# A graph kernel's edge tables built from 16-bit codes, with a repeat check over 4 neighbours instead of 12

## The chip, the cores and the metric

The kernel runs on one core of one Trainium2 chip. The metric is the device time of one execution in microseconds (us), the median of three runs. Below, TensorE is PE, VectorE is DVE, ScalarE is ACT, GpSimd is POOL and SyncE is SP.

## The reference

A graph of 12500 nodes with 64 features and 212500 directed edges, sorted by destination (`argsort(dst)`), each node having a loop edge too. Three sums over the edges are computed, with small dense layers and row normalisations around them:

```python
deg  = segment_sum(1, dst) + 1              # the reference adds one more loop edge
norm = rsqrt(deg)[src] * rsqrt(deg)[dst]
gcn  = lambda h, W, b: segment_sum((h @ W)[src] * norm, dst) + b
x = layernorm(x + softmax(gcn(concat(elu(gcn(x[:, :32], ..)), elu(gcn(x[:, 32:], ..))), W_fuse, b_fuse)))
z = segment_sum(mlp3(x[src]), dst)
x = layernorm(x + mlp3(concat(x, z)))
```

## The kernel before

The stages run one after the other, with a barrier of all engines between them: `prepare` (tables of the edges, degrees of the nodes), `normalise`, the writing of a table of scaled features, the first edge sum (which also writes count matrices to HBM), two dense stages and two more edge sums that read those matrices back. Only `prepare`, and one scale of an activation in the first edge sum (L1140), are touched by the change.

`prepare` cuts the destinations into windows of 4 nodes. A window is one partition; 128 windows are a group, and 25 groups are worked in 5 chunks of 5 groups (`GC = 5`, so a chunk is N = 640 elements wide in every partition). For a chunk c:

- *find rows*: for each group, how many of the 1664 rows of 128 sorted edges begin below the window's first node. One group of five is counted by DVE (L495), four by ACT with a Sign pass each (L397). `locate_rows` (L501, L503) turns the counts into row numbers.
- *gather*: POOL issues five indirect DMAs (L383) that fetch two neighbouring rows of edges, 256 sources and 256 destinations, into each window's partition.
- *relate* (ACT, L410 and L412): two passes per group over the 256 destinations, one squared (how far off the window), one scaled by 128.
- *make codes* (DVE, L511 to L522): six operations put source and destination into one float code per edge, with a penalty for edges outside the window, and fold the two rows into one by a minimum.
- *turn* (PE, L452): five transposes of 128x128 put windows along the free dimension, in PSUM tile `ps_key`.
- *split codes* (DVE, L546 to L571): from PSUM to int32, then masks and shifts into `loT` (source within its block of 128), `blockT` (the block), `signT` (which half and which node of a pair) and four `masks` that PE sums into degrees (L463).
- *compare codes* (DVE, L531 and L536): ACT makes int32 codes (L420), DVE takes their low halves, and each edge is compared with its next 12 neighbours (`REACH = 12`). ACT sums the hits (L424). Too many repeats in one partition raise `flag`, and the kernel takes its general path in place of the fast one.

Each engine works in the order in which the code is written. DVE goes through `make_codes(c)`, `place_tiles` (only at c = 1), DVE's own count for chunk c + 2, `split_codes(c)`, `locate_rows(c + 2)`, `compare_codes(c)`. ACT goes through `to_ints(c)`, the four Sign passes of chunk c + 2, `relate(c + 1)`, `count_same(c)`. The loads of the weights and of the features `X` are on SP's queue (L351 to L356), behind a wait for the gather of chunk 1. After the last chunk DVE copies the window degrees (L630), takes the largest features (L634), puts the degrees in order and works out the flag (L638 to L656).

Of the kernel before, what the change touches and what calls it, by code (L numbers as in the profile page):

```python
# [35 lines left out]
P = 128  # L36
NODES = 12500
EDGES = 212500
F = 64
# [12 lines left out]
BYTE = 256  # L52
PAD_DST = 16383
# [18 lines left out]
REACH = 12  # L72

NEAR = MAXCOUNT - (P - 1 - MAXCOUNT) // REACH
EXP1 = 1 << 23
FAR = float(1 << 22)

UNIT = 9
MIDDLE = (WN - 1) / 2
# [95 lines left out]
def build(nc, a, out):  # L175
    with ExitStack() as ctx:
# [89 lines left out]
        less = sb("less", [P, 3, GROUPS], F32)  # L266
        trash = sb("trash", [P, 1], F32)

        def prepare():
# [17 lines left out]
            code_i = scratch(12 * TILES, N, I32).rearrange("p (g e) -> p g e", g=GC)  # L287
            low_half = scratch(12 * TILES, N, F32).bitcast(mybir.dt.uint16) \
                .rearrange("p (g e h) -> p g e h", g=GC, h=2)[:, :, :, 0]
            at = 12 * TILES + 4 * N  # L290
# [3 lines left out]
            spare = Hf[:, 36:36 + 4 * N // F, :].rearrange("p a b -> p (a b)")  # L294
            rels = [t.rearrange("p (g r e) -> p g r e", g=GC, r=2)
                    for t in (scratch(at, 2 * N, F32), spare[:, 0:2 * N])]
            pens = [t.rearrange("p (g r e) -> p g r e", g=GC, r=2)
                    for t in (scratch(at + 8 * N, 2 * N, F32), spare[:, 2 * N:4 * N])]
            low_i = scratch(at + 16 * N, 2 * N, I32).rearrange("p (g r e) -> p g r e", g=GC, r=2)
# [12 lines left out]
            code_16 = parts[:, REACH * N:(REACH + 1) * N].bitcast(mybir.dt.uint16) \  # L312
                .rearrange("p (g e) -> p g e", g=GC)
            with nc.psum_tensor("ps_key", [P, 2, 2, 512], F32) as ps_key, \
# [5 lines left out]
                    nc.sbuf_tensor("win_deg", [P, GROUPS * WN], BF16) as win_deg, \  # L320
                    nc.sbuf_tensor("ones_16", [P, 2], BF16) as ones_16, \
                    nc.sbuf_tensor("pairs", [P, GROUPS // GC], F32) as pairs, \
                    nc.sbuf_tensor("bad", [P, 5], F32) as bad, nc.sbuf_tensor("sums", [1, 6], F32) as sums, \
# [6 lines left out]
                ints_made, code_i_read = sem("ints_made"), sem("code_i_read")  # L330
                gathered = [sem(f"gathered{c}") for c in range(CHUNKS)]
                codes_made, turned, codes_read = sem("codes_made"), sem("turned"), sem("codes_read")
# [7 lines left out]
                with nc.Block() as block:  # L340
# [49 lines left out]
                    def _(act):  # L390
# [10 lines left out]
                        def relate(c):  # L401

                            dst = got[c % 2][:, :, 1:4:2, :]
                            rel, pen = rels[c % 2], pens[c % 2]
                            act.wait_ge(gathered[c], 16 * GC)
                            if c >= 2:
                                act.wait_ge(codes_made, c - 1)
                            for g in range(GC):
                                n = GC * c + g
                                nc.scalar.activation(pen[:, g, :, :], dst[:, g, :, :], ACT.Square,  # L410
                                                     bias=less[:, 1, n:n + 1])
                                last = nc.scalar.activation(rel[:, g, :, :], dst[:, g, :, :], ACT.Identity,  # L412
                                                            scale=float(P), bias=less[:, 2, n:n + 1])
                            last.then_inc(rel_made, 1)

                        def to_ints(c):
                            act.wait_ge(codes_made, c + 1)
                            if c:
                                act.wait_ge(code_i_read, c)
                            nc.scalar.activation(code_i, code[:, c % 2, :, :], ACT.Copy).then_inc(ints_made, 1)  # L420
# [9 lines left out]
                        for c in range(CHUNKS):  # L430
                            to_ints(c)
                            if c + 2 < CHUNKS:
                                find_rows(c + 2)
# [5 lines left out]
                    def _(pe):  # L439
# [6 lines left out]
                        for c in range(CHUNKS):  # L446

                            pe.wait_ge(codes_made, c + 1)
                            if c >= 2:
                                pe.wait_ge(codes_read, c - 1)  # L450
# [28 lines left out]
                    def _(dve):  # L479
# [3 lines left out]
                        nc.vector.tensor_scalar(less[:, 1, :], base_i, -1.0, -MIDDLE, ALU.mult, ALU.add)  # L483
                        nc.vector.tensor_scalar(less[:, 2, :], base_i, -float(P), -MIDDLE * P, ALU.mult, ALU.add)

# [20 lines left out]
                        def make_codes(c):  # L506

                            src = got[c % 2][:, :, 0:4:2, :]
                            rel, pen = rels[c % 2], pens[c % 2]
# [3 lines left out]
                            chain.link(nc.vector.tensor_scalar(pen[:, :, :, :], pen[:, :, :, :], MIDDLE * MIDDLE, FAR,  # L513
                                                               ALU.is_gt, ALU.mult))
                            chain.link(nc.vector.tensor_tensor(rel[:, :, :, :], rel[:, :, :, :], pen[:, :, :, :],
                                                               ALU.add))
                            chain.link(nc.vector.scalar_tensor_tensor(rel[:, :, :, :], low_i, -(WN - 1.0),
                                                                      rel[:, :, :, :], ALU.mult, ALU.add))
                            chain.link(nc.vector.scalar_tensor_tensor(rel[:, :, :, :], src, float(WN),
                                                                      rel[:, :, :, :], ALU.mult, ALU.add))  # L520

                            nc.vector.tensor_tensor(code[:, c % 2, :, :], rel[:, :, 0, :], rel[:, :, 1, :],  # L522
                                                    ALU.min).then_inc(codes_made, 1)
                            dve.wait_ge(codes_made, c + 1)

                        def compare_codes(c):
# [4 lines left out]
                            nc.vector.tensor_copy(code_16, low_half).then_inc(code_i_read, 1)  # L531
                            dve.wait_ge(code_i_read, c + 1)
                            if c:
                                dve.wait_ge(same_read, c)
                            for t in range(REACH):
                                last = nc.vector.tensor_tensor(same[:, t, :, 0:P - 1 - t],  # L536
                                                               code_16[:, :, 0:P - 1 - t],
                                                               code_16[:, :, t + 1:P], ALU.is_equal)
                            last.then_inc(same_made, 1)

                        def split_codes(c):
                            to = slice(N * c, N * c + N)
                            dve.wait_ge(turned, c + 1)
                            ci = low_i.rearrange("p g r e -> p (g r e)")
                            for h, n in ((0, 4), (1, GC - 4)):
                                last = nc.vector.tensor_scalar(ci[:, 4 * P * h:4 * P * h + n * P],  # L546
                                                               ps_key[:, c % 2, h, 0:n * P], MIDDLE * P, None,
                                                               ALU.add)
                            last.then_inc(codes_read, 1)
                            dve.wait_ge(codes_read, c + 1)  # L550
                            cj = ci[:, N:2 * N]
                            ci = ci[:, 0:N]
                            chain.link(nc.vector.tensor_scalar(cj, ci, 127, None, ALU.bitwise_and))
                            if c < TABLE // N:
                                chain.link(nc.vector.tensor_copy(loT[:, to], cj))
                            chain.link(nc.vector.tensor_scalar(cj, ci, 7, None, ALU.logical_shift_right))
                            chain.link(nc.vector.tensor_scalar(ci, cj, -1 - (P * WN - WN), None, ALU.bitwise_and))
# [5 lines left out]
                            dve.wait_ge(masks_made, c + 1)  # L563
                            if c == TABLE // N:
                                return
                            chain.link(nc.vector.tensor_scalar(ci, cj, 2, None, ALU.logical_shift_right))
                            chain.link(nc.vector.tensor_scalar(blockT[:, to], ci, 255.0, None, ALU.min))
                            chain.link(nc.vector.tensor_scalar(ci, cj, 1, None, ALU.bitwise_and))
                            chain.link(nc.vector.tensor_scalar(cj, cj, 2, None, ALU.bitwise_and))
                            chain.link(nc.vector.tensor_scalar(ci, ci, BYTE - 1.0, 1.0, ALU.mult, ALU.add))  # L570
                            chain.link(nc.vector.scalar_tensor_tensor(signT[:, to], cj, -1.0, ci, ALU.add,  # L571
                                                                      ALU.mult))
# [57 lines left out]
                        nc.vector.tensor_copy(win_deg[:, :], ps_win[:, 0:GROUPS * WN]).then_inc(win_ready, 1)  # L630

                        dve.wait_ge(x_loaded, 16)
                        for u in range(UNITS):
# [13 lines left out]
                        nc.vector.tensor_scalar(bad[:, 1:2], bad[:, 3:4], NEAR - 0.5, None,  # L647
                                                ALU.is_gt).then_inc(bad_made, 1)
# [309 lines left out]
        def first_sum(parts):  # L958
# [8 lines left out]
            with nc.psum_tensor("ps_cnt", [P, RING, DUO, 256], F32) as ps_cnt, \  # L967
# [57 lines left out]
                with nc.Block() as block:  # L1025
# [83 lines left out]
                    def _(act):  # L1109
# [16 lines left out]
                        def expand(j, what):  # L1126
# [11 lines left out]
                            else:  # L1138
# [3 lines left out]
                                                            scale=2.0 * d - 1.0)  # L1142
# [761 lines left out]
```

## Time and profile before

| what | value |
|---|---|
| median of 3 runs | 2219.96 us (2218.79 to 2220.53) |
| profiled execution | 2217.56 us, its span 2215.7 us |
| DVE busy, whole span | 1260.2 us (57%) |
| PE busy, whole span | 1913.4 us (86%) |
| end of the five chunks (L630 starts) | 145.98 us |
| first operation of the first edge sum on DVE | 182.72 us |

The span runs from the first to the last instruction; 1.9 us of the profiled execution lie around it. The times of a timeline are counted from the span's start, and the duration printed for an instruction overlaps the next one's start a little, so the distance from start to start is what an operation takes of its engine's time.

### The profile page before, as it was taken

How to read it: one execution, taken by the hardware profiler on the slowest of the kernel's cores; microseconds unless marked ns; L12 is line 12 of the kernel's file. 1: busy time of each engine (PE TensorE's matmuls, PEld its weight loads, DVE VectorE, ACT ScalarE, POOL GpSimd, SP SyncE). 2: the span in 40 equal slices, each digit the busy share in tenths (PEclk: the TensorE clock that was granted, in tenths of full speed). 3: DMA queues.
4: the chain of work that ended last, by engine and by line, in shares of the span. 5: the costliest groups of instructions: out<-in, count | busy, mean ns of one | idle time of the engine just before them, and what ended most of it. 6: DMA issues, size and time to landing. Idle time of an engine off the chain costs nothing. (4 is left out here: it accounts for less than half of the span.)

```text
span 2215.7 us, 42908 instructions
## 1 busy us (share of the span) xinstructions
PE 1913.4 (86%) x17527; PEld 1683.7 (76%) x17527; DVE 1260.2 (57%) x2340; ACT 951.7 (43%) x1936; POOL 1244.8 (56%) x1007
## 2 busy tenths in 40 slices
PE   0005999999999999898899999995988999999997
PEld 0004888888888888776799889894677999999965
DVE  6988999999999998464233543435530010101048
ACT  5736999999999999563000000001320000000043
POOL 3214888778878778110476666662106666666610
PEclk9999999999999999997999999997989999999998
DMA  3303554555454544203787778770057877778502
GB/s 104 104 1 137 200 202 192 198 197 196 190 194 188 193 187 188 119 0 149 293 307 307 282 285 308 266 308 10 0 237 267 305 307 296 286 301 304 207 15 46
DMA packets 70775, 436.29 MB, mean 197 GB/s; under 512 B 32195, under 2 KB 36280, under 8 KB 55480
## 3 DMA queue, kind: packets, MB, share of 16 engines
q1 hardware_dynamic: 35992, 387.08, 44.3%
q0 software_dynamic: 31568, 36.89, 6.3%
q10 hardware_dynamic: 3024, 9.64, 1.1%
q8 instruction: 137, 2.24, 0.4%
q14 instruction: 54, 0.44, 0.1%
HBM read 292.25 MB, written 141.28 MB: 196 GB/s over the span
## 5 line engine op out<-in xcount | busy, mean ns | idle before, releaser
L908 POOL DMA_INDIRECT rows<-table_dram,row_idx x924 | 1169.3, 1265 | 577.2 <-issue 239.7
L1309 PE MATMUL ps_sum<-region,HL 128*128 128x256 fp8e4 x7840 | 902.0, 274 | 5.0 <-DVE HL L794 5.0
L1309 PEld LDWEIGHTS ps_sum<-region,HL 128*128 128x128 f16 x7840 | 766.0, 99 | 94.0 <-DVE HL L794 5.2
L1161 ACT ACTIVATE region<-ps_cnt 128x392 uint16<-128x392 f32 x1280 | 615.3, 515 | 66.8 <-PE ps_cnt L1199 55.0
L1178 PE MATMUL ps_out<-region,HL 128*128 128x256 fp8e4 x3920 | 640.9, 272 | 1.4 <-ACT sums_t L1115 1.4
L1199 PE MATMUL ps_cnt<-hot_k,hot_l 128*128 128x196 bf16 x2560 | 574.0, 250 | 51.4 <-DVE hot_k L1061 51.4
L1178 PEld LDWEIGHTS ps_out<-region,HL 128*128 128x128 f16 x3920 | 364.0, 98 | 30.0 <-issue 1.9
L1336 ACT ACTIVATE sums_t<-ps_sum 128x256 f32<-128x256 f32 x80 | 30.6, 382 | 787.1 <-PE ps_sum L1309 742.8
L916 DVE TENSOR_TENSOR hot_g<-rel,iota_k 128x512 f16<-128x512 f16 x231 | 96.9, 422 | 443.8 <-PE ps_g L946 442.4
L1199 PEld LDWEIGHTS ps_cnt<-hot_k,hot_l 128*128 128x128 bf16 x2560 | 253.9, 100 | 80.9 <-ACT region L1161 49.7
L1061 DVE TENSOR_TENSOR hot_k<-hot_b,weight 128x1600 bf16<-128x1600 bf16 x320 | 301.3, 981 | 0.0
L1049 DVE TENSOR_TENSOR hot_b<-block,iota_k 128x800 bf16<-128x800 f16 x320 | 181.3, 567 | 58.4 <-ACT weight L1140 58.4
L1072 DVE TENSOR_TENSOR hot_l<-soft,iota_k 128x2048 bf16<-128x2048 f16 x160 | 194.6, 1216 | 0.0
L946 PE MATMUL ps_g<-hot_g,rows 128*128 128x128 f16 (+7 forms) x1116 | 94.7, 212 | 11.1 <-DVE hot_g L916 10.8
L822 DVE COPY Hf<-ps_node 128x128 f32<-128x128 f32 x49 | 14.3, 291 | 136.1 <-PE ps_node L954 136.1
L954 PE MATMUL ps_node<-merge,sums_t 128*128 128x64 f32 x588 | 83.7, 268 | 8.5 <-ACT sums_t L1336 7.4
L946 PEld LDWEIGHTS ps_g<-hot_g,rows 128*128 128x128 f16 x1116 | 76.0, 98 | 16.9 <-issue 11.9
L845 DVE TENSOR_TENSOR soft<-Hf,ps_node 128x128 f32<-128x128 f32 x49 | 14.0, 287 | 128.7 <-PE ps_node L954 128.4
L954 PEld LDWEIGHTS ps_node<-merge,sums_t 128*128 128x128 f32 x588 | 77.3, 193 | 11.2 <-ACT sums_t L1336 8.2
L835 ACT ACTIVATE soft<-soft 128x128 f32<-128x128 f32 x49 | 15.2, 309 | 133.7 <-DVE soft L851 133.7
L383 POOL DMA_INDIRECT region<-edge_rows_in,row_of x25 | 27.9, 1116 | 70.1 <-DVE row_of L503 64.0
L452 PE MATMUL ps_key<-ident,Hf 128*128 128x128 f32 x25 | 6.6, 432 | 67.1 <-DVE Hf L522 67.1
(201 smaller groups left out, 1407.7 us busy)
## 6 DMA issues: line engine op xcount, KB each, us to landing
region<-counts_dram SPq DMA_DIRECT2D x78, 3136.0 KB
counts_dram<-region SPq DMA_DIRECT2D x40, 3136.0 KB, 10.7
rows<-table_dram,row_idx POOLq DMA_INDIRECT x924
table_dram<-HL ACTq DMA_DIRECT2D x21, 448.0 KB, 15.2
out_dram<-X SPq DMA_DIRECT2D x13, 224.0 KB
region<-row_first_in SPq DMA_DIRECT2D x1, 832.0 KB, 4.9
region<-edge_rows_in,row_of POOLq DMA_INDIRECT x25, 3.7
region<-edge_rows_in SPq DMA_DIRECT2D x1, 309.0 KB
```

The source lines that it names most:

```text
L908: nc.gpsimd.indirect_dma_start(out=rows[:, TB * k + i, :], out_offset=None, in_=self.table, in_offset=bass.IndirectOffsetOnAxis(ap=row_idx ...
L916: nc.vector.tensor_tensor(hot_g[:, n % self.HOTS, :, :].rearrange("p t (s q) -> p t s q", q=WIDE), rel_4[:, TB * n:TB * n + TB, :].unsquee ...
L946: mm = nc.tensor.matmul(self.bank(b)[:, lo - BANK * b:up - BANK * b], rows[:, TB * k + i, :], hot_g[:, n % self.HOTS, i, lo - at:up - at], ...
L954: mm = nc.tensor.matmul(to[:, F * c:F * c + F], sums_t[:, P * c:P * c + P], merge[:, :], start=True, stop=True)
L1049: nc.vector.tensor_tensor(hot_b[:, at, :, :].rearrange("p w (s q) -> p w s q", q=WIDE), block_4[:, b, PART * part:PART * part + PART, :].u ...
L1061: nc.vector.tensor_tensor(hot_k[:, part_slot(j, part), :, :, :].rearrange("p w d (s q) -> p w d s q", q=WIDE), hot_b[:, part % (BATCH // P ...
L1072: nc.vector.tensor_tensor(hot_l[:, n % 2, :, :].rearrange("p w (s q) -> p w s q", q=WIDE), lo_4[:, b, own, :].unsqueeze(2).broadcast_to((P ...
L1161: nc.scalar.activation(duo_out(buffer(j), d), duo_in(d), ACT.Copy).then_inc(evicted, 1)
L1178: mm = nc.tensor.matmul(ps_out[:, 0:DP], HL[:, h, :], counts8[buffer(j)][:, h, :], start=h == 0, stop=h == NB - 1, skip_group_check=True)
L1199: mm = nc.tensor.matmul(ps_cnt[:, d % RING, k % DUO, 0:KEYS], hot_l[:, k // BATCH % 2, k % BATCH, :], hot_k[:, part_slot(j, k // PART), k ...
L1309: mm = nc.tensor.matmul(ps_sum[:, t % 2, 0:DP], HL[:, h, :], counts8[t % 3][:, h, :], start=h == 0, stop=h == NB - 1)
L1336: nc.scalar.activation(sums_t[:, e % 3, :], what, ACT.Copy, scale=unit).then_inc(copied, 1)
```

## The change

The code of an edge becomes 16 bits: the place in its window (0 to 3) in the upper 2 bits, the source (below 2^14) in the lower 14. ACT makes `(dst - first node) * 2^14` in one pass per group; DVE adds the source and takes the minimum of both rows and of 65535 as unsigned numbers, so that edges outside the window (negative, or 4 and more) become 65535. ACT writes both the 16-bit codes for the repeat check (`to_ints`) and, from PSUM, the 16-bit turned codes (`to_keys`), which were DVE's L546. The tables follow by masks and shifts on 16-bit data; `signT` is put together as the bits of a bf16 number. The four masks become "below the next place" instead of "equal to the place", and the degrees follow by subtraction. Repeats are looked for among 4 neighbours, with a lower limit, and a largest degree above 64 raises the flag as well.

```diff
+LIGHT = (127 - 8) << 7
...
-REACH = 12
-NEAR = MAXCOUNT - (P - 1 - MAXCOUNT) // REACH
+MAXDEG = 64
+REACH = 4
+NEAR = MAXCOUNT - 1 - (MAXDEG - 2 - (MAXCOUNT - 1)) // REACH
+STEP = 1 << 14
+NO_CODE = float((1 << 16) - 1)
...
                         def relate(c):
-                                nc.scalar.activation(pen[:, g, :, :], dst[:, g, :, :], ACT.Square,
-                                                     bias=less[:, 1, n:n + 1])
-                                last = nc.scalar.activation(rel[:, g, :, :], dst[:, g, :, :], ACT.Identity,
-                                                            scale=float(P), bias=less[:, 2, n:n + 1])
+                                last = nc.scalar.activation(rels[c % 2][:, g, :, :], dst[:, g, :, :], ACT.Identity,
+                                                            scale=float(STEP), bias=less[:, 1, n:n + 1])
...
+                        def to_keys(c):
+                            act.wait_ge(turned, c + 1)
+                            if c >= 2:
+                                act.wait_ge(keys_read, c - 1)
+                            nc.scalar.activation(key_16[c % 2],
+                                                 ps_key[:, c % 2, :, :].rearrange("p a b -> p (a b)")[:, 0:N],
+                                                 ACT.Copy).then_inc(keys_made, 1)
...
                         for c in range(CHUNKS):
                             to_ints(c)
+                            to_keys(c)
                             if c + 2 < CHUNKS:
                                 find_rows(c + 2)
...
                         def make_codes(c):
-                            chain.link(nc.vector.tensor_scalar(low_i, src, 127, None, ALU.bitwise_and))
...
+                            chain.link(nc.vector.tensor_tensor(fold_i, rels[c % 2][:, :, :, :], src, ALU.add))
+                            fold_u = fold_i.bitcast(U32)
+                            nc.vector.scalar_tensor_tensor(code[:, c % 2, :, :], fold_u[:, :, 0, :], NO_CODE,
+                                                           fold_u[:, :, 1, :], ALU.min,
+                                                           ALU.min).then_inc(codes_made, 1)
...
                         def compare_codes(c):
-                            nc.vector.tensor_copy(code_16, low_half).then_inc(code_i_read, 1)
+                            chain.link(nc.vector.tensor_scalar(next_16, code_16, NO_CODE - 1, None, ALU.min))
...
                         def split_codes(c):
+                            dve.wait_ge(keys_made, c + 1)
                             for k in range(WN):
-                                last = nc.vector.tensor_scalar(masks[:, k, :], ci, float(k), None, ALU.is_equal)
+                                last = nc.vector.tensor_scalar(masks[:, k, :], key,
+                                                               min(float(STEP * (k + 1)), NO_CODE), None, ALU.is_lt)
                             last.then_inc(masks_made, 1)
                             if c == TABLE // N:
                                 return
+                            chain.link(nc.vector.tensor_scalar(one, key, 127, None, ALU.bitwise_and))
+                            chain.link(nc.vector.tensor_scalar(two, key, 7, 127, ALU.logical_shift_right,
+                                                               ALU.bitwise_and))
+                            nc.vector.tensor_copy(loT[:, to], one)
+                            chain.link(nc.vector.tensor_copy(blockT[:, to], two))
+                            chain.link(nc.vector.tensor_scalar(one, key, 4, STEP >> 4, ALU.logical_shift_right,
+                                                               ALU.bitwise_and))
+                            chain.link(nc.vector.tensor_scalar(two, key, 2 * STEP, LIGHT, ALU.bitwise_and,
+                                                               ALU.bitwise_or))
+                            nc.vector.tensor_tensor(signT[:, to].bitcast(U16), one, two,
+                                                    ALU.bitwise_or).then_inc(keys_read, 1)
...
+                        chain.link(nc.vector.tensor_copy(run_16[:, :, :], run_deg))
+                        nc.vector.tensor_copy(own_deg[:, :, 0:1], run_16[:, :, 0:1])
+                        nc.vector.tensor_tensor(own_deg[:, :, 1:WN], run_16[:, :, 1:WN], run_16[:, :, 0:WN - 1],
+                                                ALU.subtract).then_inc(win_ready, 1)
...
+                        chain.link(nc.vector.tensor_scalar(bad[:, 3:4], bad[:, 3:4], NEAR - 0.5, None, ALU.is_gt))
+                        chain.link(nc.vector.tensor_reduce(bad[:, 5:6], deg[:, :], AX, ALU.max))
+                        nc.vector.scalar_tensor_tensor(bad[:, 1:2], bad[:, 5:6], MAXDEG + 0.5, bad[:, 3:4], ALU.is_gt,
+                                                       ALU.add).then_inc(bad_made, 1)
...
-                                                            scale=2.0 * d - 1.0)
+                                                            scale=BYTE * (1.0 - 2.0 * d))
```

In the rows of the program's order below, `region` is the scratch memory in which most tables of this stage lie, `Hf` the float codes, and `HL` the 16-bit codes and the hits.

DVE, first chunk, from the gathered edges to the first mask, before:

```order
L511 TENSOR_SCALAR region<-region 128x1280 [waits gathered0]
L513 TENSOR_SCALAR region<-region 128x1280 [waits rel_made,step_p]
L515 TENSOR_TENSOR region<-region 128x1280 [waits step_p]
L517 SCALAR_TENSOR_TENSOR region<-region 128x1280 [waits step_p]
L519 SCALAR_TENSOR_TENSOR region<-region 128x1280 [waits step_p]
L522 TENSOR_TENSOR Hf<-region 128x640 [waits step_p]
L495 TENSOR_SCALAR region,rows_below<-region,first 128x1664 [waits codes_made]
L546 TENSOR_SCALAR region<-ps_key 128x512 [waits turned,step_p]
L546 TENSOR_SCALAR region<-ps_key 128x128
L553 TENSOR_SCALAR region<-region 128x640 [waits codes_read]
```

DVE at the same place and on to the chunk's last table, after the change:

```order
L516 TENSOR_TENSOR region<-region 128x1280 [waits rel_made,gathered0]
L518 SCALAR_TENSOR_TENSOR Hf<-region 128x640 [waits step_p]
L500 TENSOR_SCALAR region,rows_below<-region,first 128x1664 [waits codes_made]
L544 TENSOR_SCALAR region<-region 128x640 [waits keys_made,step_p]
L544 TENSOR_SCALAR region<-region 128x640 x3
L549 TENSOR_SCALAR region<-region 128x640
L550 TENSOR_SCALAR region<-region 128x640 [waits step_p]
L552 CAST loT<-region 128x640 [waits step_p]
L553 CAST blockT<-region 128x640
L554 TENSOR_SCALAR region<-region 128x640 [waits step_p]
L556 TENSOR_SCALAR region<-region 128x640 [waits step_p]
L558 TENSOR_TENSOR signT<-region 128x640 [waits step_p]
```

Six operations became two, the reads of PSUM are gone from DVE, and where DVE waited for PE (`turned`) it now waits for ACT (`keys_made`).

ACT from the codes of the first chunk on, before:

```order
L420 ACTIVATE region<-Hf 128x640 [waits codes_made]
L397 ACTIVATE region,rows_below<-region,less 128x1664
L397 ACTIVATE region,rows_below<-region,less 128x1664 [waits signs_summed] x3
L410 ACTIVATE Hf<-region,less 128x256 [waits gathered1,signs_summed]
L412 ACTIVATE Hf<-region,less 128x256
```

And after the change:

```order
L417 ACTIVATE HL<-Hf 128x640 [waits codes_made]
L423 ACTIVATE region<-ps_key 128x640 [waits turned]
L397 ACTIVATE region,rows_below<-region,less 128x1664
L397 ACTIVATE region,rows_below<-region,less 128x1664 [waits signs_summed] x3
L409 ACTIVATE Hf<-region,less 128x256 [waits gathered1,signs_summed]
```

The four Sign passes (L397), whose counts DVE waits for in `locate_rows`, now stand behind an operation that waits for PE's transposes.

## Rows read from the trace of the kernel before

**Rows 1.** Page, busy tenths in 40 slices of 55.4 us.
```profile
DVE  6988999999999998464233543435530010101048
```
**Rows 2.** Waits of DVE from 34 to 146 us (in total, times, longest).
```profile
DVE region L546 <- PE ps_key L452: 3.4, 2, 1.9
```
**Rows 3.** Timeline of DVE: start, busy us, line, shapes, [idle before].
```profile
26.04 4.63 DVE L584 TENSOR_SCALAR region<-Hf 128x128 bf16<-128x128 int32 x16
...
33.70 0.82 DVE L511 TENSOR_SCALAR region<-region 128x1280 int32<-128x1280 int32 x1
...
38.47 1.49 DVE L519 SCALAR_TENSOR_TENSOR region<-region 128x1280 f32<-128x1280 int32 x1
39.99 0.82 DVE L522 TENSOR_TENSOR Hf<-region 128x640 f32<-128x640 f32 x1
40.85 1.95 DVE L495 TENSOR_SCALAR_CACHE_REDUCE region<-region,first 128x1664 bf16<-128x1664 f32 x1
...
44.29 0.49 DVE L555 CAST loT<-region 128x640 uint8<-128x640 int32 x1
...
45.88 1.70 DVE L561 TENSOR_SCALAR region<-region 128x640 bf16<-128x640 int32 x4
...
51.11 0.17 DVE L501 TENSOR_SCALAR rows_below<-rows_below 128x4 f32<-128x4 f32 x1
...
51.92 4.72 DVE L536 TENSOR_TENSOR HL<-HL 128x635 bf16<-128x635 uint16 x12
56.56 0.82 DVE L511 TENSOR_SCALAR region<-region 128x1280 int32<-128x1280 int32 x1
...
63.71 0.48 DVE L608 CAST row_idx<-ps_tile 128x309 uint32<-128x309 f32 x1
...
66.98 1.95 DVE L495 TENSOR_SCALAR_CACHE_REDUCE region<-region,first 128x1664 bf16<-128x1664 f32 x1
...
145.98 0.25 DVE L630 CAST win_deg<-ps_win 128x100 bf16<-128x100 f32 x1
```
**Rows 4.** Timeline of DVE, fourth chunk: the first read of the transposed codes.
```profile
114.52 0.89 DVE L546 TENSOR_SCALAR region<-ps_key 128x512 int32<-128x512 f32 x2 [1.86 <-PE ps_key L452]
```
**Rows 5.** Page, costliest groups: count, then busy us, mean ns of one.
```profile
L1161 ACT ACTIVATE region<-ps_cnt 128x392 uint16<-128x392 f32 x1280 | 615.3, 515 | 66.8 <-PE ps_cnt L1199 55.0
...
L1336 ACT ACTIVATE sums_t<-ps_sum 128x256 f32<-128x256 f32 x80 | 30.6, 382 | 787.1 <-PE ps_sum L1309 742.8
...
L1061 DVE TENSOR_TENSOR hot_k<-hot_b,weight 128x1600 bf16<-128x1600 bf16 x320 | 301.3, 981 | 0.0
```
**Rows 6.** Timeline of ACT, first chunk: the first Sign pass, the first two of relate.
```profile
41.50 1.67 ACT L397 ACTIVATE region<-region,less 128x1664 bf16<-128x1664 f32 x1
...
48.71 0.51 ACT L410 ACTIVATE Hf<-region,less 128x256 f32<-128x256 int32 x1
49.12 0.49 ACT L412 ACTIVATE Hf<-region,less 128x256 f32<-128x256 int32 x1
```
**Rows 7.** Timeline of DVE behind the chunks: the largest features, the sum of degrees.
```profile
146.15 7.45 DVE L634 TENSOR_REDUCE tops<-X 128x1 f32<-128x448 f32 x14
...
153.87 0.26 DVE L642 TENSOR_REDUCE bad<-deg 128x1 f32<-128x100 f32 x1
```
**Rows 8.** Timelines of POOL and ACT: the first gather's issue, and its first use.
```profile
19.27 1.16 POOL L383 DMA_INDIRECT region<-edge_rows_in,row_of  x1 [9.21 <-DVE row_of L503]
```
**Rows 9.** Timeline of ACT: the wait for that gather.
```profile
28.14 0.51 ACT L410 ACTIVATE region<-region,less 128x256 f32<-128x256 int32 x1 [2.42 <-DMA region<-edge_rows_in,row_of]
```
**Rows 10.** Timeline of SP: the load of the features.
```profile
46.19 0.86 SPq L356 DMA_DIRECT2D X<-x_blocks_in  x1
```
**Rows 11.** Transfers of tile X: us from issue to landing.
```profile
DMA to landing us min/median/max: 22.8/22.8/22.8
```
**Rows 12.** Transfers of tile region, 51 to 60 us: the gathers of the third chunk.
```profile
DMA to landing us min/median/max: 7.4/8.7/8.9
```
**Rows 13.** DMA queues from 54 to 58 us: packets, MB, share of 16 engines.
```profile
q1 hardware_dynamic: 850, 0.87, 111.0%
```

More of the change, by code:

```diff
@@ L265, in build @@
         first = sb("first", [P, GROUPS], F32)
-        less = sb("less", [P, 3, GROUPS], F32)
+        less = sb("less", [P, 2, GROUPS], F32)
         trash = sb("trash", [P, 1], F32)
@@ L293, in prepare @@
             at += 32 * N
[L294 to L299, printed above, removed]
+            spare = Hf[:, 36:36 + 2 * N // F, :].rearrange("p a b -> p (a b)")
+            rels = [t.rearrange("p (g r e) -> p g r e", g=GC, r=2) for t in (scratch(at, 2 * N, F32), spare)]
+            fold_i = scratch(at + 8 * N, 2 * N, I32).rearrange("p (g r e) -> p g r e", g=GC, r=2)
+            key_16 = [scratch(at + 16 * N + 2 * c * N, N // 2, F32).bitcast(U16) for c in range(2)]
+            part_16 = [scratch(at + 20 * N + 2 * c * N, N // 2, F32).bitcast(U16) for c in range(2)]
             at += 24 * N
@@ L311, in prepare @@
             same = parts[:, 0:REACH * N].bitcast(BF16).rearrange("p (t g e) -> p t g e", t=REACH, g=GC)
-            code_16 = parts[:, REACH * N:(REACH + 1) * N].bitcast(mybir.dt.uint16) \
-                .rearrange("p (g e) -> p g e", g=GC)
+            code_16, next_16 = (parts[:, (REACH + k) * N:(REACH + k + 1) * N].bitcast(U16)
+                                .rearrange("p (g e) -> p g e", g=GC) for k in range(2))
             with nc.psum_tensor("ps_key", [P, 2, 2, 512], F32) as ps_key, \
@@ L329, in prepare @@
                     sem(n) for n in ("row_f_made", "signs_summed", "rel_made"))
-                ints_made, code_i_read = sem("ints_made"), sem("code_i_read")
+                ints_made = sem("ints_made")
                 gathered = [sem(f"gathered{c}") for c in range(CHUNKS)]
-                codes_made, turned, codes_read = sem("codes_made"), sem("turned"), sem("codes_read")
+                codes_made, turned, keys_made, keys_read = (
+                    sem(n) for n in ("codes_made", "turned", "keys_made", "keys_read"))
                 same_made, same_read, masks_made, masks_read = (
@@ L418, in to_ints @@
                             if c:
-                                act.wait_ge(code_i_read, c)
-                            nc.scalar.activation(code_i, code[:, c % 2, :, :], ACT.Copy).then_inc(ints_made, 1)
+                                act.wait_ge(same_made, c)
+                            nc.scalar.activation(code_16, code[:, c % 2, :, :], ACT.Copy).then_inc(ints_made, 1)
+                        def to_keys(c):
[5 more added lines that the diff above has]
+                                                 ACT.Copy).then_inc(keys_made, 1)
                         def count_same(c):
@@ L449, in _ @@
                             if c >= 2:
-                                pe.wait_ge(codes_read, c - 1)
+                                pe.wait_ge(keys_made, c - 1)
                             for g in range(GC):
@@ L482, in _ @@
                         nc.vector.tensor_scalar(less[:, 0, :], base_i, -1.0, 0.5, ALU.mult, ALU.add)
-                        nc.vector.tensor_scalar(less[:, 1, :], base_i, -1.0, -MIDDLE, ALU.mult, ALU.add)
-                        nc.vector.tensor_scalar(less[:, 2, :], base_i, -float(P), -MIDDLE * P, ALU.mult, ALU.add)
+                        nc.vector.tensor_scalar(less[:, 1, :], base_i, -float(STEP), None, ALU.mult)
                         nc.vector.tensor_scalar(trash[:, :], base_i[:, 0:1], 1.0 / WN, float(SINK), ALU.mult, ALU.add)
@@ L542, in split_codes @@
                             to = slice(N * c, N * c + N)
[L543 to L557, printed above, removed]
+                            key, (one, two) = key_16[c % 2], part_16
+                            dve.wait_ge(keys_made, c + 1)
                             if c:
```

39 lines of the change are left out of this document (7 added, 32 removed).

## The prediction

> **What bounds the kernel now.** I read the page's slices first, to see which engine fills the stretch that the change touches: DVE is at 8 or 9 tenths in the slices from 55 to 166 us, where `prepare` lies [rows 1]. The waits of DVE there come next: in the 112 us of the five chunks it waits 3.4 us in all, for PE's transposes in the last two [rows 2]. So the chunks are DVE's own instructions, one after the other, and the stage ends when DVE does. The timeline gives each one's price and the marks: the first chunk's `make_codes` starts at 33.70 us, the second's at 56.56, and the copy of the window degrees behind the fifth at 145.98 [rows 3]. That is 112.28 us, 22.86 for the first chunk. All stages behind this one start at a barrier, so what the chunks lose, the kernel loses, unless a later start collides with something.
>
> **What is removed is on the path, but it does not all come back.** After the change DVE has some 10 us of work in a chunk, and a chain through three engines becomes the longer one. ACT now reads the transposed codes (`to_keys`) and only then makes its four Sign passes for the chunk after next; DVE needs their counts in `locate_rows`, before it may compare. I add the steps of one chunk from start to start.
>
> - Make codes: the add over 1280 elements at the price of L519, 38.47 to 39.99 = 1.52; the minimum over 640 at the price of L522, 39.99 to 40.85 = 0.86 [rows 3]. Together 2.38, where six operations took 40.85 - 33.70 = 7.15.
> - PE's transposes, as now: 1.86 from the codes to DVE's first read [rows 4].
> - `to_keys`: not in the trace. ACT's copies out of PSUM take 515 ns for 392 elements and 382 for 256 [rows 5], 0.98 ns per element, so 640 take 0.515 + 248 x 0.98 / 1000 = 0.76. Bounds: 0.52 (as for 392) and 1.03 (twice that). I take 0.76, since two rows lead there.
> - Four Sign passes, as now: 41.50 to 48.71 = 7.21 [rows 6].
> - Locate rows: 2 x 0.17 = 0.34 [rows 3].
> - Compare: an operation that clips the codes, and 4 comparisons. Twelve take 51.92 to 56.56 = 4.64 [rows 3], so four take 1.55. The clip is a one-source operation on 16-bit data, of which the trace has no dense one. On 32-bit data 640 elements take 0.49 and 1280 take 0.82, thus 0.33 of the 0.49 goes by the elements [rows 3]. For two sources, 1280 elements of 32 bits take 1.49, and 1600 of 16 bits 0.98 [rows 3, 5]: about twice the elements in the time. If that holds for one source too, 0.33 becomes 0.165, and the operation 0.33 with 0.04 to the next start: 0.37. Bounds: 0.53 (as on 32 bits) and 0.29 (4.63 / 16, an operation over 128 elements [rows 3]). I take 0.37. Compare is 1.92.
>
> Sum for a chunk: 2.38 + 1.86 + 0.76 + 7.21 + 0.34 + 1.92 = 14.47. What lies beside it: DVE's own count 2.0 (1.95 [rows 3] and the reading of its sum), `split_codes`, and in the second chunk `place_tiles` (63.71 to 66.98 = 3.27 [rows 3]), all inside the 9.83 from the codes to the last Sign pass. `split_codes`: 4 masks at 1.70 / 4 - 0.16 = 0.265, 1.06 in all; four shifts and masks at 0.37; two casts to 8 bits, left at their 32-bit price of 0.53 [rows 3]; one two-source operation 0.53; sum 4.13. In the second chunk 2.0 + 3.27 + 4.13 = 9.40, which still fits. ACT's `relate` is one pass per group in place of two, 5 x 0.41 = 2.05 [rows 6], beside the 2.26 of locate and compare. Its sum of the hits shrinks with the compares and is behind `relate`, where nothing waits for it.
>
> The fourth chunk has no Sign passes, so DVE's split is on the path: 2.38 + 1.86 + 0.76 + 4.13 + 1.92 = 11.05. The fifth has only the masks: 2.38 + 1.86 + 0.76 + 1.06 + 1.92 = 7.98. The five: 3 x 14.47 + 11.05 + 7.98 = 62.44, against 112.28, a gain of 49.84. The end of the chunks moves from 145.98 to 96.1.
>
> **Behind the chunks** three small operations stand for the copy of the degrees, and two more, one a maximum over 100 degrees, in the flag. At 0.17 to 0.29 each (the sum over 100 degrees takes 0.26 [rows 7]) four more cost 0.9. The largest-feature pass (7.45 us [rows 7]) covers PE's degree matmuls and ACT's last sum, as now; if that cover went, ACT's sum over 4 x 640 hits would cost 2.5 at the 0.98 ns above. The profiled execution has 2217.56 us: less 49.84, plus 0.9, it gives 2168.6. The median of the runs shown is 2.4 above that execution, so I put the sum on the median: 2219.96 - 48.9 = 2171.
>
> **What is late next: the gathers.** POOL's gather of a chunk starts when `locate_rows` is done, and there are 9 us between the first one's issue and its use, 19.27 to 28.14 [rows 8, 9]. For the third chunk, rows are located at 33.70 + 12.55 = 46.25, so in a quiet queue the data are there at 55.4; ACT's `relate` wants them at 33.70 + 14.47 + 12.21 = 60.4. For the fifth: located at 62.64 + 12.55 = 75.2, landed at 84.3, related at 86.4, and DVE wants them at 88.2. Both have slack, but 5.0 and 1.8 us only, where now nobody waits for them.
>
> **Rivals.**
>
> 1. *The third chunk's gather is held up by the load of X.* SP issues X at 46.19 [rows 10], and that hangs on the gather of the second chunk, which is not moved; it lands 22.8 us later, at 69.0 [rows 11]. Now the gather comes 5 us behind X, and takes 7.4 to 8.9 us from issue to landing [rows 12]; from 54 to 58 us, with four of its five parts issued, only SP's queue moves packets [rows 13]. After the change it is issued together with X. With 8.9 us on the last of five issues (46.5 + 4 x 1.3 + 8.9 = 60.6) the delay is 0.2; if all of it has to wait for the end of X it is 69.0 - 60.4 = 8.6, and the time 2180. The Trainium skill (DMA: Bandwidth & Descriptors, Queues, rings and completion order) says that each DMA engine goes round the queues that have work, packet by packet; by that the gather would share from the start and be on time. The row just named does not agree: one queue had the engines alone for 4 us while the other had work. So I keep the delay as possible, and think less of its full size, since the first gathers are now issued before X's packets are in the queue.
>
> 2. *DVE stays the bound.* Then only its own work counts: 2.38 + 2.0 + 4.13 + 0.34 + 1.92 = 10.77 a chunk, 3.27 more in the second, 8.43 and 5.36 in the last two, 49.4 in all: a gain of 62.9 less 0.9, and 2158. For it speaks that DVE hardly waits now [rows 2]; against it, the order, in which the Sign passes (7.21) cannot start before `to_keys`.
>
> 3. *16-bit work is no cheaper than 32-bit.* With 0.53 for each chained operation the clips cost 0.16 more five times, the masks 0.64 in each of the last two chunks, the shifts 0.64 in the fourth, and in the second chunk 10.68 no longer fits into 9.83: 0.80 + 1.28 + 0.64 + 0.85 = 3.6, and 2175. With the other bounds (0.29, and `to_keys` at 0.52) it is 2169. The Trainium skill (VectorE: DVE Perf Modes, The perf-mode tier table) gives 693 ns for a one-source copy of 2048 16-bit elements at four a cycle; an estimate from it is 0.33 for 640, so by that page the time stays at 2171. No run shown here has such an operation.
>
> 4. *Slower: the flag goes up.* With the lower limit, 4 repeats among near neighbours in one partition of one chunk send the kernel to its general path. Its degrees alone take 3328 one-hot operations on DVE (two for each of 1664 columns); at the 0.29 of such an operation over 128 elements [rows 3] that is 965 us, and the time over 3100. It decides from 4 repeats or a degree of 65 on. Counted on the reference's edges, the most in a partition is 2, and the largest degree 35, so this needs a table that is built otherwise than the diff says.
>
> **How the numbers follow.** The forecast with rival 3 as its upper part: 0.78, own range 2168 to 2177. Rival 1, over 2177: 0.11. Rival 2: 0.05. Part of the gain given back in a later stage: 0.04, half of it all. Rival 4: 0.02. Faster by over 0.2% (4.4 us, about what a measurement tells from no change) are the first three and half of the fourth: 0.96; within it 0.02; slower 0.02. Rival 1 spreads up to 2180, rival 2 ends at 2158, and the unknown prices give 2169 to 2176, so 2165 to 2182 leaves out less than 2 in 10.
>
> **What would show it.** In the profile after: the copy of the degrees at 96 us (from 94 to 105); DVE idle 0.4 to 3.7 us before `locate_rows` in the first three chunks, released by ACT's Sign passes; 14.5 us from one `make_codes` to the next; `to_keys` near 0.76; masks near 0.33. A wait of ACT's `relate` for a gather's DMA in the third chunk would be rival 1. The forecast is wrong if the chunks still take over 70 us, or if the stages behind, counted from the degrees' copy, differ by more than 3 us.

## The result, and the profile after

The changed kernel takes 2169.79 us (median of 4 runs, 2166.84 to 2170.99) against 2220.24 for the one before (4 runs, 2218.79 to 2221.78): a ratio of 0.9767, 95% interval 0.9755 to 0.978. The forecast was 2171. The profiled execution took 2169.61 us, its span 2167.7.

DVE's timeline of the changed kernel holds the marks that answer to [rows 3, 4, 7]: start, busy us, engine, line, operation, shapes and, where it sat idle, for how long and on whom.

```profile
5.20 1.03 DVE L494 CAST region<-region 128x1664 f32<-128x1664 int32 x1 [0.26 <-DMA region<-row_first_in]
...
30.01 1.48 DVE L516 TENSOR_TENSOR region<-region 128x1280 int32<-128x1280 f32 x1
31.52 0.82 DVE L518 SCALAR_TENSOR_TENSOR Hf<-region 128x640 f32<-128x640 uint32 x1
...
34.58 1.03 DVE L544 TENSOR_SCALAR region<-region 128x640 bf16<-128x640 uint16 x4 [0.24 <-ACT region L423]
...
35.88 0.33 DVE L550 TENSOR_SCALAR region<-region 128x640 uint16<-128x640 uint16 x1
36.24 0.49 DVE L552 CAST loT<-region 128x640 uint8<-128x640 uint16 x1
...
42.08 0.17 DVE L506 TENSOR_SCALAR rows_below<-rows_below 128x4 f32<-128x4 f32 x1 [3.69 <-ACT region L397]
...
42.37 0.33 DVE L528 TENSOR_SCALAR HL<-HL 128x640 uint16<-128x640 uint16 x1
42.73 1.76 DVE L532 TENSOR_TENSOR HL<-HL 128x635 bf16<-128x635 uint16 x4
44.42 1.48 DVE L516 TENSOR_TENSOR region<-Hf,region 128x1280 int32<-128x1280 f32 x1
...
56.06 0.17 DVE L506 TENSOR_SCALAR rows_below<-rows_below 128x4 f32<-128x4 f32 x1 [0.21 <-ACT region L397]
...
61.08 1.49 DVE L516 TENSOR_TENSOR region<-region 128x1280 int32<-128x1280 f32 x1 [2.61 <-ACT region L409]
...
75.06 1.48 DVE L516 TENSOR_TENSOR region<-Hf,region 128x1280 int32<-128x1280 f32 x1
...
79.62 1.09 DVE L544 TENSOR_SCALAR region<-region 128x640 bf16<-128x640 uint16 x4 [2.21 <-ACT region L423]
...
85.47 1.49 DVE L516 TENSOR_TENSOR region<-region 128x1280 int32<-128x1280 f32 x1
...
92.92 0.26 DVE L620 CAST run<-ps_win 128x100 bf16<-128x100 f32 x1
...
104.26 0.14 DVE L651 CAST flag<-sums 1x1 int32<-1x1 f32 x1
```

The five chunks start at 30.01, 44.42, 61.08, 75.06 and 85.47 (the rows of L516) and end at 92.92: 14.41, 16.66, 13.98, 10.41 and 7.45 us, 62.91 in all, where 62.44 was worked out and 112.28 was there before. Two things in these rows were not in the sum: the first chunk starts 3.69 us earlier than before, 3.22 of them from the cast of the row heads (`row_first`), which fell from 4.25 to 1.03 us; and the third chunk waits 2.61 us for ACT.

ACT's timeline of the same execution, for [rows 6, 9]:

```profile
32.38 0.74 ACT L417 ACTIVATE HL<-Hf 128x640 uint16<-128x640 f32 x1 [5.76 <-DVE Hf L518]
33.77 0.70 ACT L423 ACTIVATE region<-ps_key 128x640 uint16<-128x640 f32 x1 [0.65 <-PE ps_key L458]
34.37 1.67 ACT L397 ACTIVATE region<-region,less 128x1664 bf16<-128x1664 f32 x1
...
41.59 2.10 ACT L409 ACTIVATE Hf<-region,less 128x256 f32<-128x256 int32 x5
...
58.87 2.10 ACT L409 ACTIVATE region<-region,less 128x256 f32<-128x256 int32 x5 [2.92 <-issue]
...
82.64 2.10 ACT L409 ACTIVATE region<-region,less 128x256 f32<-128x256 int32 x5 [3.12 <-DMA region<-edge_rows_in,row_of]
```

The order is the one that was read from the program: codes, then `to_keys` (L423), then four Sign passes until 41.59, and only then DVE's `locate_rows`. The wait at 58.87 is `relate` of the third chunk, whose only open condition is its gather: the last of the five parts, issued at 48.27, took 10.5 us to land. The one at 82.64 (fifth chunk) is named as the gather's DMA, and costs nothing: DVE is at its comparisons until 85.47.

The waits of DVE from 33 to 120 us (in total, times, longest), against [rows 2]:

```profile
DVE rows_below L506 <- ACT region L397: 7.2, 3, 3.7
...
DVE region L544 <- ACT region L423: 4.7, 3, 2.2
DVE region L516 <- ACT region L409: 2.6, 1, 2.6
```

DVE, which waited 3.4 us in its chunks, now waits 14.5 for ACT. The bound has moved from DVE's work to a chain of DVE, PE, ACT and DVE.

### The profile page after: what moved, and what is told of

It reads as the page before. It is cut to its first block and busy times, and to the rows that moved or that the text cites. A ratio compares the mean times of both kernels' runs of the same rounds, so it can differ in the third digit from the quotient of the medians.

```text
span 2167.7 us, 42804 instructions
## 1 busy us (share of the span) xinstructions
PE 1917.6 (88%) x17527; PEld 1685.9 (78%) x17527; DVE 1201.5 (55%) x2258; ACT 923.8 (43%) x1916; POOL 1204.5 (56%) x1007
## 5 line engine op out<-in xcount | busy, mean ns | idle before, releaser
L903 POOL DMA_INDIRECT rows<-table_dram,row_idx x924 | 1136.3, 1230 | 601.8 <-issue 236.0
L1156 ACT ACTIVATE region<-ps_cnt 128x392 uint16<-128x392 f32 x1280 | 615.6, 515 | 67.3 <-PE ps_cnt L1194 55.4
L840 DVE TENSOR_TENSOR soft<-Hf,ps_node 128x128 f32<-128x128 f32 x49 | 14.1, 287 | 128.2 <-PE ps_node L949 127.8
L1529 POOL TENSOR_TENSOR region<-Hf,dinv 128x448 f32 (+1 forms) x14 | 13.7, 983 | 99.5 <-PE ps_t L1576 52.8
L1595 PEld LDWEIGHTS ps_f<-w_fuse,region 128*128 128x128 f32 x392 | 51.5, 212 | 5.1 <-issue 1.9
```

Source lines behind the costliest of these rows:

```text
L903: nc.gpsimd.indirect_dma_start(out=rows[:, TB * k + i, :], out_offset=None, in_=self.table, in_offset=bass.IndirectOffsetOnAxis(ap=row_idx ...
L1156: nc.scalar.activation(duo_out(buffer(j), d), duo_in(d), ACT.Copy).then_inc(evicted, 1)
L1595: mm = nc.tensor.matmul(ps_f[:, F * k:F * k + F], neg[c][:, m, place(k):place(k) + P], w_fuse[:, m, :], start=m == 0, stop=m == 1)
```

## The experiments

**1. What made the cast of the row heads short.** In the kernel before, POOL cleared the whole hit tile; the change made that tile a third as long. Here only the clearing is cut, in the kernel before:

```diff
-                        nc.gpsimd.memset(same, 0.0).then_inc(ones_made, 1)
+                        nc.gpsimd.memset(same[:, :, :, P - REACH:P], 0.0).then_inc(ones_made, 1)
```

> The kernel before, but POOL clears only the last 12 of each 128 places of the hit tile (720 elements a partition in place of 7680). Theory: in the kernel before, DVE's cast of the 1664 row heads (4.25 us) was held up by POOL's long memset; with a short one it takes 1.0 us, the first make_codes starts near 30.0 us in place of 33.70, and the time falls by 3.7 us to about 2216.5. Rival: the cast is slow for another reason (the transfer of the row heads, which ends just before it): it stays above 4 us, and the time stays at 2220.

Measured: 2218.46 us against 2219.77, ratio 0.999 (0.9981 to 1.0). The timelines, first of the kernel before, then of this one:

```profile
2.49 6.55 POOL L375 MEMSET HL<- 128x7680 bf16 x1
8.99 1.08 POOL L376 MEMSET zero_w<- 128x128 f16 x1
...
5.67 4.25 DVE L489 CAST region<-region 128x1664 f32<-128x1664 int32 x1 [3.07 <-DMA region<-row_first_in]
```

```profile
2.49 0.75 POOL L375 MEMSET HL<- 128x720 bf16 x1
3.19 0.20 POOL L376 MEMSET zero_w<- 128x128 f16 x1
...
5.73 1.03 DVE L489 CAST region<-region 128x1664 f32<-128x1664 int32 x1 [3.13 <-DMA region<-row_first_in]
```

The cast starts at nearly the same moment and takes 1.03 us when the memset is over, 4.25 when it runs until 9.04. The theory holds for the mechanism. In this trace the first `make_codes` starts at 30.55, 3.15 us earlier; the median moved by 1.3 us only, where 3.7 were expected, and the interval reaches 1.0: executions of this kernel ran from 2215.29 to 2224.84, so the whole time does not show the gain. Experiment 3 has the long memset again, and a cast of 4.48 us. The Trainium skill (SBUF — State Buffer, SBUF: two separate sides) says that DVE's two-port operations and POOL's share one pair of ports under an exclusive lock, held for a whole instruction. The rows agree with that: before, the cast ends 0.88 us after the long memset, and POOL's next memset (L376), which begins within the cast, takes 1.08 us where it takes 0.20 here.

**2. Whether the third chunk's gather waits behind X.**

```diff
+                        sp.wait_ge(gathered[2], 16 * GC)
                         sp.dma_start(X[:, :, :], x_blocks).then_inc(x_loaded, 16)
```

> The changed kernel, with the load of X issued only when the third chunk's gather has landed. Theory: the wait of 2.9 us in front of the third chunk's relate is that gather, held up by the packets of X; it goes, the second chunk takes 14.4 us in place of 16.7, the chunks end near 90.7 us in place of 92.9, X lands near 80 us and nobody waits for it: 2.2 us less, about 2167.5. Rival: the gather is late by itself (POOL's descriptors written beside DVE's work): the second chunk still takes 16.7 us, and the time stays at 2170.

Measured: 2162.92 us, ratio 0.9745 (0.9727 to 0.9763). The times from issue to landing of the third chunk's gathers (issues from 42 to 50 us), in the changed kernel and then in this one:

```profile
DMA to landing us min/median/max: 8.7/9.5/10.5
```

```profile
DMA to landing us min/median/max: 3.6/3.8/3.9
```

The chunks start at 30.36, 44.76, 58.74, 72.72 and 83.13 and end at 90.59 (90.7 expected): the second takes 13.98 in place of 16.66, and the wait of DVE is gone. X, issued at 52.45, lands 20.5 us later, long before anybody reads it. So the gather was held up by X, not by the making of its descriptors. The DMA queues from 46 to 48 us (packets, MB, share of 16 engines) show it too, in the changed kernel and then in this one; q1 is SP's queue, q0 POOL's:

```profile
q1 hardware_dynamic: 472, 0.47, 93.0%
```

```profile
q0 software_dynamic: 112, 0.33, 56.4%
```

In the changed kernel two of the gather's five parts had been issued by 46 us, and none of its packets moved before 48. The median lies lower than 2.3 us account for; the later stages took 2031.0 us here, and experiment 7 speaks of those.

**3. The 16-bit codes alone, and 4. the short check alone.** In the changed kernel and in the one before:

```diff
# 3
-REACH = 4
+REACH = 12
# 4
-REACH = 12
-NEAR = MAXCOUNT - (P - 1 - MAXCOUNT) // REACH
+REACH = 4
+NEAR = 4
```

> The changed kernel with 12 neighbours compared in place of 4: the 16-bit codes alone. Theory: ACT's sum over the hits (6.6 us, before each chunk's to_ints and to_keys in ACT's order) comes onto the chain beside the 8 further comparisons: chunks of 17.5, 20.7, 20.7, 17.0 and 14.1 us, 90 in place of 62.9, and the start 3.7 us later because of the long memset: +31 us, about 2201. Rival: only DVE's 8 comparisons count, 3.1 us a chunk, and the memset: +19 us, about 2189.

> The kernel before with 4 neighbours compared in place of 12 (the limit on the repeats set to 4 by hand; the check of the largest degree is left out): the short check alone. Theory: DVE is the bound, 8 comparisons less are 3.1 us a chunk and 15.5 in all, and the shorter memset gives 3.7 at the start: 2201. Rival: a wait takes the place (DVE for PE's transposes or for ACT), and less than half of it comes: above 2210.

Measured: 2196.01 us (ratio 0.9892, 0.9872 to 0.9912) for the codes alone, 2196.45 (0.9902, 0.9878 to 0.9926) for the check alone. DVE's timeline of experiment 3:

```profile
33.70 1.48 DVE L516 TENSOR_TENSOR region<-region 128x1280 int32<-128x1280 f32 x1
...
51.15 1.48 DVE L516 TENSOR_TENSOR region<-Hf,region 128x1280 int32<-128x1280 f32 x1
...
71.75 1.47 DVE L516 TENSOR_TENSOR region<-region 128x1280 int32<-128x1280 f32 x1
...
92.34 1.48 DVE L516 TENSOR_TENSOR region<-Hf,region 128x1280 int32<-128x1280 f32 x1
...
109.29 1.48 DVE L516 TENSOR_TENSOR region<-region 128x1280 int32<-128x1280 f32 x1
...
123.36 0.25 DVE L620 CAST run<-ps_win 128x100 bf16<-128x100 f32 x1
```

The chunks take 17.45, 20.60, 20.59, 16.95 and 14.07 us: 17.5, 20.7, 20.7, 17.0 and 14.1 were expected of the chain through ACT. With DVE's 8 further comparisons alone (3.1 us a chunk on top of the changed kernel's times) the third would have taken 17.1, the last two 13.5 and 10.6. The median by itself decides nothing, for 2196.01 lies between the theory's 2201 and the rival's 2189: the chunks end 30.4 us later than in the changed kernel, as the theory has it, and the stages behind took 5.2 us less, of which experiment 7 speaks. ACT's timeline of experiment 3 shows the link, its sum over the hits right in front of `to_ints` and `to_keys`:

```profile
51.26 6.60 ACT L429 ACTIVATE HL<-HL 128x7680 bf16<-128x7680 bf16 x1 [3.88 <-DVE HL L532]
57.77 0.19 ACT L429 ACTIVATION_READ_ACCUMULATOR HL<-HL 128x1 f32 x1
57.87 0.72 ACT L417 ACTIVATE HL<-Hf 128x640 uint16<-128x640 f32 x1
58.49 0.68 ACT L423 ACTIVATE region<-ps_key 128x640 uint16<-128x640 f32 x1
```

In experiment 4 DVE stays the bound, as its waits from 30 to 127 us show:

```profile
DVE region L546 <- PE ps_key L452: 3.0, 2, 1.5
```

Its chunks end at 126.69, 19.3 us earlier than before; 15.5 + 3.7 were expected. (Its median is 5 us under the 2201 expected: the later stages, again.) By the end of the chunks the codes alone bring 22.6 us, the check alone 19.3, and both together 53.1. The 11.2 that neither brings alone come from ACT's sum over the hits, which hides beside DVE's long chunks but not beside short ones: in experiment 3 each chunk from the second on is 3.5 to 3.6 us longer than the comparisons account for, some 14 us in all, from which the 2.7 go that the changed kernel loses to its late gather and experiment 3 does not.

**5. One Sign pass less for ACT, one count more for DVE, and 6. that with the late X.** In the changed kernel, and in that of experiment 2:

```diff
-            DVE_GC = 1
+            DVE_GC = 2
```

> The changed kernel with two of five groups counted by DVE in place of one, so ACT has three Sign passes a chunk in place of four. Theory: the Sign passes are on the chain, so a chunk of 14.0 to 14.4 us falls to 12.7 (then DVE's own work sets it), the second chunk stays near 16 (place_tiles, or the gather), and the first make_codes starts 3.5 us earlier, at 26.5, since ACT has six passes and not eight before it; the chunks end near 86.1 us in place of 92.9: about 2163. Rival: DVE is the bound, and one count more is 2.0 us in each of three chunks: +6 less 3.5 at the start, about 2172.

> The same, with the load of X issued only when the third chunk's gather has landed. Theory: the second chunk is then DVE's own work, 16.0 us, the wait in front of the third chunk goes, and the chunks end near 85.6 us: 5 us less than with the late X alone, about 2158. Rival: the late X comes too close to the pass over the largest features behind the shorter chunks, and DVE waits for it there: the gain is lost again, 2163 or more.

Measured: 2162.6 us (ratio 0.9737, 0.9709 to 0.9765) and 2163.05 (0.9727, 0.9699 to 0.9756). DVE's timeline of experiment 5:

```profile
26.62 1.48 DVE L516 TENSOR_TENSOR region<-region 128x1280 int32<-128x1280 f32 x1
...
36.82 0.17 DVE L506 TENSOR_SCALAR rows_below<-rows_below 128x3 f32<-128x3 f32 x1
...
39.15 1.48 DVE L516 TENSOR_TENSOR region<-Hf,region 128x1280 int32<-128x1280 f32 x1
...
56.88 1.49 DVE L516 TENSOR_TENSOR region<-region 128x1280 int32<-128x1280 f32 x1 [1.86 <-ACT region L409]
...
69.43 1.48 DVE L516 TENSOR_TENSOR region<-Hf,region 128x1280 int32<-128x1280 f32 x1
...
87.29 0.26 DVE L620 CAST run<-ps_win 128x100 bf16<-128x100 f32 x1
```

The first and third chunk fall to 12.53 and 12.55 us although DVE does more in them, and `locate_rows` (36.82) no longer waits. So the Sign passes were the longer branch there, and DVE's work is not the bound of the changed kernel. Of the 5.6 us by which the chunks end earlier than in the changed kernel, 3.4 lie in front of the first chunk, where ACT has six Sign passes and not eight. The second chunk is 17.73 long, 1.86 of it a wait: the gather again. In experiment 6 the timelines show where that wait went, first ACT's, then DVE's:

```profile
67.19 2.10 ACT L410 ACTIVATE Hf<-region,less 128x256 f32<-128x256 int32 x5 [2.14 <-issue]
```

```profile
69.40 1.49 DVE L517 TENSOR_TENSOR region<-Hf,region 128x1280 int32<-128x1280 f32 x1 [1.48 <-ACT Hf L410]
```

The chunks end at 87.22, not at 85.6. With chunks this short, X, issued at 48.86, meets the gather of the fourth chunk (issued from 53.64 on, the last part at 59.17, landing 8.0 us later) in place of the third's. The rival named for experiment 6 was not it either: the pass over the largest features had X in time. By the trace the late X gains nothing here, the two medians do not tell the kernels apart, and the 2158 expected was missed. The medians of experiments 2, 5 and 6 lie below the changed kernel's 2169.79, but the intervals of their ratios overlap with its own. What the traces show is that their chunks end earlier, by 2.3, 5.6 and 5.7 us.

**7. The changed kernel once more.** No edit.

> The changed kernel once more, for its stages: the same program, so what differs from its first profile behind the chunks is not the change. Theory: the stages from the first edge sum on, whose code is the same in both kernels, differ between executions of one kernel by as much as the 4 us that the changed kernel seems to lose there (2037.2 us from the first one-hot to the end against 2033.0 before). Rival: they take 2037 again, within 1 us, and the loss belongs to the change.

One execution, 2168.63 us. The stages behind `prepare` took 2036.6 us from the first one-hot to the end of the span, 2037.2 in the first profile and 2033.0 before. Taken by itself that is the rival's number. But those stages are the same code in all the kernels here, but for one scale, and the same measure is 2043.3 in experiment 1, 2031.0 in 2, 2032.0 in 3, 2027.1 in 4, 2033.5 in 5 and 2036.2 in 6: it has nothing to do with which of the two ways the tables are made (1 and 4 make them as before, and lie at both ends). And one kernel differs in itself: the seven runs of the kernel before that went with experiments 5 to 7 took 2216.14 to 2226.48 us, the shortest at a mean granted clock (of TensorE, as a share of full speed) of 0.976, the two longest at 0.971. The nine profiles go the same way: four with a mean granted clock of 0.975 took 2027.1 to 2033.0 us in these stages, five with 0.969 to 0.973 took 2033.5 to 2043.3. So the 4 us are inside what executions differ by, and are not shown to belong to the change. What sets the clock was not tried: the five executions of the changed kernel all had 0.969 to 0.973, those of experiment 2, which differs by one wait, 0.973 to 0.976.

## Why the prediction was right, point by point

- *DVE bounds the stage and the rest shifts with it.* Right: 112.28 us became 62.91, and the first one-hot of the first edge sum came 52.2 us earlier (182.7 to 130.5, first and last start in the rows of the one-hot line in both traces, before and after):

```profile
L1049 DVE TENSOR_TENSOR hot_b<-block,iota_k x320: 559/566/577, 182.7 to 900.4; 128x800 bf16<-128x800 f16 x160
```

```profile
L1044 DVE TENSOR_TENSOR hot_b<-block,iota_k x320: 558/567/577, 130.5 to 848.7; 128x800 bf16<-128x800 f16 x160
```

- *The chain of a chunk, 14.47.* Right in order and size: 14.41 and 13.98 where no gather was late. Make codes 2.37 (2.38); from codes to `to_keys` 1.39, and `to_keys` 0.60 to the next start, together 0.63 less than the 1.86 + 0.76 taken: the 1.86 was a wait of DVE, whose first read came 0.48 after the end of the transposes as the profile gives it, where ACT's came 0.04 after; Sign passes 7.22 (7.21); from them to the end of locate 0.78 in the first chunk (0.34 was taken, without the time that DVE needs to start behind ACT); compare 2.05 (1.92). Experiment 5 confirms that this chain, and not DVE's work, sets the pace in the first and third chunk; in the second, with `place_tiles`, the two are within 0.2 us (the wait of `locate_rows` at 56.06).
- *16-bit one-source operations at 0.33.* Right: masks and shifts take 0.32 to 0.33, the casts to 8 bits 0.49, as priced. Rival 3 did not happen, nor did rival 2 (DVE waits 14.5 us) or rival 4 (the time would be over 3100).
- *Split on the path in the last two chunks.* Right: 10.41 and 7.45 against 11.05 and 7.98; most of the difference is `to_keys` again.
- *The third chunk's gather has 5 us of slack, or waits behind X.* The slack was lost: `relate` started at 58.87 where it could have started at 55.95, and DVE waited 2.61 (1.31 in experiment 7, the same program). This is rival 1 at a third of its full price of 8.6, and experiment 2 shows it. The forecast's own term for it was 0. The reason given for less than the full price does not fit the rows: the first part of the gather was issued at 42.73, X at 42.19, and X's packets went first.
- *A term that the sum did not have:* the 3.69 us at the start. Of these 3.22 come from the shorter memset, as experiments 1 and 3 show; the other 0.47 is an earlier start of the cast (5.20 in place of 5.67, and 5.22 to 5.73 in the other runs), which waits for its transfer. The tile's length was in the diff, and the memset's end and DVE's cast side by side in the trace, but the prediction begins at the first chunk and has no word on what runs before it.
- *Behind the chunks 0.9 more.* Right: from the degrees' copy to the flag 10.51 before (to the start of the last of these operations, at 156.49), 11.34 after.
- *The stages behind.* The prediction named a difference of over 3 us there as a sign against it, and there are 5.1 from the degrees' copy on (2069.7 to 2074.8), 0.8 of them in the flag. The rest is the 4 us of experiment 7. So the total owes part of its closeness to luck: two errors of about the same size, 3.7 us gained at the start and about 4 lost behind, cancel, and the second is one by which executions of one program differ.

The gain, then: 49.4 us in the chunks and 3.7 in front of them, less 0.8 in the flag and, between these two profiles, the 4 behind it. That it is larger than the sum of the two halves of the change (22.6 and 19.3 by the end of the chunks, the memset in the second) is the part that no step of the prediction spoke of. It says of ACT's sum over the hits that nothing waits for it; that holds for 4 neighbours, and experiment 3 shows that it does not for 12.

## What to carry to other kernels

When work is taken from the engine that bounds a stage, do not subtract it: write down the longest chain through the other engines in their written order, and take the larger of the two for each pass of the loop. Then look at what had slack only because the stage was slow, first of all transfers, and at what ran beside a long instruction of another engine. Two halves of a change can be worth more together than apart, when one removes the work that the other uncovers.

## What the runs showed of the hardware

A DVE cast of 1664 elements took 1.03 us alone and 4.25 to 4.48 beside a POOL memset of 6.5 us: the cast ended 0.88 us after the memset, and the profile books the whole of it as DVE's busy time. The third chunk's gather on POOL's queue took 3.6 to 3.9 us from issue to landing when X was not yet issued and 8.7 to 10.5 when the load of X stood on SP's queue; of its packets none moved from 46 to 48 us, while SP's queue took 93% of the engines' time.
